# Equal edge chunks with the carried slot last in its row, weights folded first, tables built by GpSimd

### What is the reference?

```python
# x: (12500, 256) f32; src, dst: (200000,) int32, sorted by dst; H = 8 heads of DK = 32
k = (h @ Wk.T + bk).reshape(n, H, DK)
q = (h @ Wq.T + bq).reshape(n, H, DK)
v = (h @ Wv.T + bv).reshape(n, H, DK)
k = jnp.einsum('nhd,hde->nhe', k, rel_att)
v = jnp.einsum('nhd,hde->nhe', v, rel_msg)
score = jnp.einsum('ehd,ehd->eh', q[dst], k[src]) * rel_pri / sqrt_dk
m = jax.ops.segment_max(score, dst, num_segments=n)
ex = jnp.exp(score - m[dst])
z = jax.ops.segment_sum(ex, dst, num_segments=n)
attn = ex / z[dst]
agg = jax.ops.segment_sum(v[src] * attn[:, :, None], dst, num_segments=n)
trans = agg.reshape(n, 256) @ Wa.T + ba
alpha = jax.nn.sigmoid(skip)
h_out = trans * alpha + h * (1.0 - alpha)
# result = layernorm(x + h_out)
```

### Which lines change?

The 200000 edges are cut into J = 105 chunks of EC = 1905 edges instead of 104 of 1919 and one of 424. The lists are stored in DRAM as rows of C + 2 with F + 1 pads ahead of each chunk's edges, F = 14, and the carried slot is group F of partition 0 instead of group 0. VectorE's work on that slot moves with it. In the set-up, TensorE folds the weights without waiting for the tables; much of the tables, constants and fills goes from VectorE to GpSimd; the small bias loads are issued by ScalarE; the first two x tiles are loaded ahead of the padded lists. In the projection, the residual rows of the next tile are computed ahead of the present tile's sums. Some waits of VectorE on its own earlier steps are written out.

```diff
-    EC = C - 1
+    EC = -(-E // -(-E // (C - 1)))
     J = -(-E // EC)
+    F = C - 1 - EC
...
             for k, wm in enumerate((Wk, Wv, Wq, Wa)):
                 sp.dma_start(wl[:, k], wm.rearrange("(a p) i -> p a i", p=P)).then_inc(wts_in, 16)
-            for k, bm in enumerate((bk, bv, bq, ba)):     # and pcol, skc: now issued by ScalarE
...
             load_tile(Tile2(0, 0), 0)
             load_tile(Tile2(0, 1), STEP)
+            for pad, arr in ((dst_pad, dst), (src_pad, src)):
+                sp.dma_start(bass.AP(pad.tensor, RW + F + 1, [[RW, J - 2], [1, EC + 2]]),
+                             bass.AP(arr.tensor, EC - 1, [[EC, J - 2], [1, EC + 2]])).then_inc(pads_in, 16)
...
                 sp.wait_ge(carry_out, c.at(16))
-                sp.wait_ge(gat[c.slot][0], c.landed(32))
+                sp.wait_ge(gat[c.slot][F // 2], c.landed(16 * PAIRS[F // 2][1]))
-                sp.dma_start(kv[0:1, c.slot, 0, D:2 * D], bass.AP(acc_dram.tensor, row, [[WC, 1], [1, D]]))\
+                sp.dma_start(kv[0:1, c.slot, F, D:2 * D], bass.AP(acc_dram.tensor, row, [[WC, 1], [1, D]]))\
...
         def _(pool):
+            # index tables, table_b, gsel, nu2, codes, runs, yy, xr, ... with after() on GpSimd
+            after(pool.tensor_tensor(table_b[:, :, :], wide, bc(nu2[:, :], 1, G), ALU.add))
...
+            pool.memset(ys[:, :], -BIG).then_inc(tables, 1)
...
         def _(pe):
-            pe.wait_ge(tables, 1)
-            pe.wait_ge(wts_in, N_WTS)
-            pe.wait_ge(fold_in, 1)
+            pe.wait_ge(wts_in, 16 * 4)
+            pe.wait_ge(rel_in, 16 * 2 * HPB)
+            pe.wait_ge(ident_rdy, 1)
             for k in range(4):
+                pe.wait_ge(fold_in, k + 1)
...
         def _(act):
+            def tile(t, kv_here, q_here, x_next):
+                query_part(t, 0)
+                copy_xT(t.next().next())
+                store_res(t.next(), x_next)
+                query_part(t, 1)
+                store_tile(t, kv_here)
+                store_q(t, q_here)
...
+            def residual_rows(t):
                 v.wait_ge(x_in[t.par], t.landed())
                 v.wait_ge(res_out[t.par], t.landed())
                 v.scalar_tensor_tensor(out=res[:, t.par], in0=xt[:, t.par], scalar=skc[:, 4:5], in1=bc(ba_w[:, :], 1, 2),
                                        op0=ALU.mult, op1=ALU.add).then_inc(res_sum, 1)
+
+            def add_bias(t, ahead=True):
+                if ahead:
+                    residual_rows(t.next())
                 v.wait_ge(kv_mm, t.done(credit=2))
...
             def weigh(c, t):
                 if t == 0:
                     v.wait_ge(ex_rdy, c.at())
+                if t == F // 4:
                     v.wait_ge(carry_in, c.at(32))
...
             # VectorE's loop body
-                    settle(c, count[0])
-                    forward(c)
-                    multiply(n1, 0)
+                    seam = count[0]
+                    forward(c, seam)
+                    multiply(n1, 0, c, seam)
...
                     either(c)
-                    first_max(c)
                     top(c, c)
...
                     weigh(c, 0)
                     norm_b(c)
-                    first_weight(c, c)
                     norm_c(p, c)
...
                     scores(n1, 3)
+                    first_max(c)
                     weigh(c, 3)
+                    first_weight(c, c)
```

More of the change, by code:

```diff
@@ L80, in gnn_program @@
     assert SM <= 512
-    TAIL = 16 * (-(-(JX * EC + C + 16 - E) // 16))
-    EP = 2 + E + TAIL
+    RW = C + 2
+    L = E - (J - 1) * EC + 1
+    TAIL = 16 * (-(-(JX * RW - (J - 1) * RW - (F + 1 + L)) // 16))
+    EP = (J - 1) * RW + (F + 1 + L) + TAIL
+    T = TAIL // 16
+    assert J - 1 <= P
     NPAIR = -(-N // (2 * P))
@@ L226, in gnn_program @@
         wts_in = sem("wts_in")
+        rel_in = sem("rel_in")
+        bias_in = sem("bias_in")
+        ident_rdy = sem("ident_rdy")
+        tab_cp = sem("tab_cp")
+        cnt_rdy = sem("cnt_rdy")
         knots_in = sem("knots_in")
@@ L365, in _ @@
                     sp.dma_start(rfold[DK * q:DK * q + DK, k, :, DK * q:DK * q + DK],
[L366 to L382, removed]
+                                 rm.rearrange("(a q) d e -> q d a e", q=HPB)[q]).then_inc(rel_in, 16)
             def load_tile(t, base):
@@ L405, in load_chunk @@
             def load_chunk(c, s):
-                first = sp.value_load(base_i[0:1, bass.ds(s, 1)], min_val=0, max_val=EP - C - 2)
+                first = sp.value_load(base_i[0:1, bass.ds(s, 1)], min_val=0, max_val=EP - RW)
                 second = sp.snap(first + 1)
@@ L510, in _ @@
                                base=0, pattern=[[1, P]], channel_multiplier=-1).then_inc(consts, 1)
-            pool.memset(codes[:, :], 1.0).then_inc(consts, 1)
+            after(pool.memset(ident[:, :], 0.0))
+            pool.affine_select(out=ident[:, :], in_=ident[:, :], compare_op=ALU.not_equal, fill=1.0,
+                               base=0, pattern=[[-1, P]], channel_multiplier=1).then_inc(ident_rdy, 1)
+            pool.memset(zero_rows, 0.0).then_inc(zero_rdy, 1)
+            pool.memset(padi[:, 0:T], 1 << 20).then_inc(pad_tile, 1)
@@ new lines, in _ @@
+            pool.memset(padi[:, T:2 * T], 0).then_inc(pad_tile, 1)
+            after(pool.iota(grid[:, :], pattern=[[-1, G]], base=0, channel_multiplier=1,
+                            allow_small_or_imprecise_dtypes=True))
+            after(pool.iota(nu[:, :], pattern=[[-1, P]], base=P, channel_multiplier=0,
+                            allow_small_or_imprecise_dtypes=True))
+            after(pool.iota(pickr[:, 0:1], pattern=[[0, 1]], base=0, channel_multiplier=1,
+                            allow_small_or_imprecise_dtypes=True))
@@ new lines, in _ @@
+            for j in range(3):
+                after(pool.tensor_scalar(gsel[:, j], grid[:, :], float(j * G), None, ALU.is_equal))
+            after(pool.tensor_tensor(gsel[:, 1], gsel[:, 1], gsel[:, 2], ALU.add))
+            after(pool.tensor_scalar(gsel[:, 0], gsel[:, 0], 2.0, None, ALU.mult))
+            after(pool.tensor_tensor(nu2[:, :], nu[:, :], nu[:, :], ALU.mult))
+            after(pool.tensor_copy(nu_h[:, :], nu2[:, :]))
+            after(pool.tensor_tensor(nu2[:, :], nu2[:, :], nu_h[:, :], ALU.subtract))
@@ new lines, in _ @@
+            after(pool.tensor_scalar(nu2[:, :], nu2[:, :], -1.0, 1.0, ALU.mult, ALU.add))
+            after(pool.tensor_scalar(pickr[:, 1:2], pickr[:, 0:1], float(3 * G), -1.0, ALU.is_equal, ALU.mult))
+            after(pool.tensor_scalar(pickr[:, 2:3], pickr[:, 0:1], float(3 * G + 1), None, ALU.is_equal))
+            after(pool.tensor_scalar(nu2[:, :], nu2[:, :], pickr[:, 2:3], None, ALU.mult))
+            after(pool.tensor_scalar(nu_w, nu_h[:, :], pickr[:, 1:2], None, ALU.mult))
+            after(pool.tensor_tensor(nu2[:, :], nu2[:, :], nu_w, ALU.add))
@@ new lines, in _ @@
+            after(pool.tensor_tensor(wide, bc(nu[:, :], 1, G), bc(gsel[:, 0], 2, P), ALU.mult))
+            after(pool.tensor_tensor(wide, wide, bc(gsel[:, 1], 2, P), ALU.subtract))
+            after(pool.tensor_tensor(table_b[:, :, :], wide, bc(nu2[:, :], 1, G), ALU.add))
+            pool.wait_ge(ident_rdy, 1)
+            after(pool.tensor_copy(ident_b[:, :], ident[:, :]))
+            for of in (query_i, res_i, out_i, last_i, row_i):
+                after(pool.memset(of[0:1, 0:2], 0))
+            pool.wait_ge(consts, N_CONST)
@@ new lines, in _ @@
+            pool.wait_ge(tab_cp, 3)
+            after(pool.tensor_scalar(nb_t, iota_s, float(P), None, ALU.mult))
+            after(pool.tensor_tensor(nb_t, nb_t, tabs[:, 0], ALU.add))
+            after(pool.tensor_scalar(nb_t, nb_t, float(N), None, ALU.min))
+            after(pool.tensor_copy(base_i[0:1, :], tabs[0:1, 1]))
+            after(pool.tensor_scalar(query_i[0:1, 2:SM + 2], nb_t[0:1, :], float(QW), None, ALU.mult))
+            after(pool.tensor_scalar(res_i[0:1, 2:SM + 2], nb_t[0:1, :], float(D), None, ALU.mult))
@@ new lines, in _ @@
+            after(pool.tensor_scalar(base_t[0:1, :], nb_t[0:1, :], float(N - P), float(D), ALU.min, ALU.mult))
+            after(pool.tensor_copy(out_i[0:1, 2:SM + 2], base_t[0:1, :]))
+            after(pool.tensor_scalar(base_t[0:1, :], nb_t[0:1, :], float(2 * P - N), 0.0, ALU.add, ALU.max))
+            after(pool.tensor_scalar(last_i[0:1, 2:SM + 2], base_t[0:1, :], float(2 * P), float(D), ALU.min, ALU.mult))
+            after(pool.tensor_tensor(base_t[0:1, :], tabs[0:1, 2], nb_t[0:1, :], ALU.subtract))
@@ new lines, in _ @@
+            after(pool.tensor_scalar(base_t[0:1, :], base_t[0:1, :], 0.0, float(P - 1), ALU.max, ALU.min))
+            after(pool.tensor_scalar(row_i[0:1, 2:SM + 2], base_t[0:1, :], float(WC), None, ALU.mult))
+            after(pool.tensor_scalar(nbw_t[:, :], nb_t, float(P), None, ALU.add))
+            after(pool.memset(codes[:, :], 1.0))
+            after(pool.memset(runs[:, :, :], -BIG))
```

(123 more changed lines are left out.)

135 lines of the change are left out of this document (54 added, 81 removed).

### What did one profiled run look like?

One profiled execution on the slowest core, in us unless ns is written; L12 is line 12 of the kernel. 1 busy time (PEld: TensorE's weight loads), 2 busy tenths in 40 slices (PEclk: granted clock), 3 DMA queues, 4 the chain that ended last, 5 costly groups with the idle time before them and its releaser, 6 DMA issues.

```text
span 3038.7 us, 54798 instructions
## 1 busy us (share of the span) xinstructions
PE 2493.1 (82%) x12807; PEld 1673.9 (55%) x12807; DVE 2179.7 (72%) x4912; ACT 1088.8 (36%) x3217; POOL 1642.0 (54%) x1673
## 2 busy tenths in 40 slices
PE   4877868888888888888888888888888888888875
PEld 3444435565555555555556555555556555555543
DVE  5555557777777777777777777777777777777754
ACT  1222223334333333334333433333333333343332
POOL 0000037766666665666666666666666666666552
PEclk9999978888888888888888888888888888888876
DMA  3555567766666666666666666666666666666675
GB/s 101 195 193 194 196 198 229 213 207 203 197 191 198 203 206 190 195 208 198 200 192 199 208 201 185 204 200 201 194 195 203 206 196 192 202 202 204 185 153 106
DMA packets 300607, 588.18 MB, mean 194 GB/s; under 512 B 73205, under 2 KB 182369, under 8 KB 300545
## 3 DMA queue, kind: packets, MB, share of 16 engines
q0 software_dynamic: 132000, 432.64, 49.8%
q1 hardware_dynamic: 128609, 97.58, 10.4%
q10 hardware_dynamic: 39984, 57.81, 5.4%
HBM read 486.15 MB, written 103.45 MB: 194 GB/s over the span
## 4 chain that ended last, share of the span: by engine, by line
PE 41%; issue 25%; DVE 18%; ACT 8%; DMA 5%; DVEq 1%; POOL 1%; ACTq 1%; SPq 0%; POOLq 0%
PE bank L682 14%; PE bank L657 12%; DVE prod L1160 8%; PE bank L586 3%; DMA kv<-x 3%; PE bank L699 2%; PE bank L643 2%; PE bank L627 2%; ACT scratch L890 2%; PE bank L590 2%; PE bank L700 2%; ACT onehot L857 2%; ACT tT L882 1%; DMA z_first<-sum_rows 1%; DVE ln L1269 1%
## 5 line engine op out<-in xcount | busy, mean ns | idle before, releaser
L530 POOL DMA_INDIRECT kv<-kv_rows,src_l x1650 | 1636.6, 992 | 1358.4 <-PE bank L682 527.9
L657 PE MATMUL bank<-qs,onehotT 128*128 128x256 bf16 x4923 | 777.8, 304 | 281.4 <-DVE prod L1160 281.4
L682 PE MATMUL bank<-kv,onehot 128*128 128x264 f32 x3240 | 942.8, 440 | 45.1 <-DVE kv L1252 45.0
L682 PEld LDWEIGHTS bank<-kv,onehot 128*128 128x128 f32 x3240 | 673.3, 220 | 186.0 <-issue 68.3
L657 PEld LDWEIGHTS bank<-qs,onehotT 128*128 128x128 bf16 x4923 | 477.0, 106 | 468.7 <-DVE prod L1160 307.0
L1160 DVE TENSOR_TENSOR prod<-kv,bank 128x512 f32<-128x512 f32 x872 | 561.9, 646 | 31.7 <-PE bank L657 27.7
L1242 DVE TENSOR_TENSOR kv<-kv 128x1024 f32<-128x1024 f32 (+1 forms) x432 | 497.1, 1151 | 32.3 <-DMA z_first<-sum_rows 32.3
L1167 DVE TENSOR_REDUCE score<-prod 128x32 f32<-128x1024 f32 (+1 forms) x436 | 501.8, 1151 | 3.9
L857 ACT ACTIVATE onehot<-bank 128x512 f32<-128x512 f32 (+1 forms) x432 | 242.7, 562 | 305.2 <-PE bank L627 305.2
L866 ACT ACTIVATE onehotT<-bank 128x512 bf16<-128x512 f32 (+1 forms) x440 | 237.6, 566 | 141.9 <-PE bank L643 141.9
L904 ACT ACTIVATE yy<-yy,ln 128x256 f32<-128x256 f32 x110 | 66.0, 600 | 610.5 <-DVE ln L1277 610.5
(11 more groups left out here) (191 smaller groups left out, 2223.0 us busy)
## 6 DMA issues: line engine op xcount, KB each, us to landing
kv<-kv_rows,src_l POOLq DMA_INDIRECT x1650, 4.0
kv_rows<-kv ACTq DMA_DIRECT2D x49, 512.0 KB, 2.8
qs<-q_rows SPq DMA_DIRECT2D x111, 192.0 KB
q_rows<-kv ACTq DMA_DIRECT2D x49, 384.0 KB, 2.6
sum_rows<-acc SPq DMA_DIRECT2D x108, 132.0 KB, 3.5
result<-yy SPq DMA_DIRECT2D x110, 128.0 KB
last_rows<-yy SPq DMA_DIRECT2D x110, 128.0 KB
xr<-res_rows SPq DMA_DIRECT2D x108, 128.0 KB, 3.5
```

The lines of the kernel that those rows point to most:

```text
L530: pool.indirect_dma_start(out=kv[:, c.slot, g, 0:2 * D], out_offset=None, in_=kv_dram, in_offset=bass.IndirectOffsetOnAxis(ap=src_l[:, c.s ...
L657: last = nc.tensor.matmul(ps_q[(k.slot * NQ + q) % 3][:, (g - g0) * D:(g - g0 + 1) * D], onehotT[:, k.slot, g], qs[:, k.slot, part], start ...
L682: last = nc.tensor.matmul(ps_agg[:, 0:WC], onehot[:, g], kv[:, c.slot, g, D:D + WC], start=(g == 0), stop=(g == G - 1))
```

### How fast was the old version?

| what | value |
|---|---|
| median of 3 runs | 3043.17 us (3042.45 to 3047.42) |
| the profiled execution's own time | 3040.43 us |
| its span in the profile | 3038.7 us |
| granted TensorE clock, mean | 0.852 of full speed |
| TensorE matmul busy | 2493.1 us (82%) |
| VectorE busy | 2179.7 us (72%) |
| GpSimd busy | 1642.0 us (54%) |
| ScalarE busy | 1088.8 us (36%) |
| DMA | 588.18 MB, mean 194 GB/s |
| chain that ended last | PE 41%, issue 25%, DVE 18%, ACT 8%, DMA 5% |

### What happened to the run time?

Faster: a run takes 5.7% less time than it did.

| what | before | after |
|---|---|---|
| median | 3044.74 us (3042.45 to 3047.42) | 2872.73 us (2871.49 to 2873.44) |
| ratio | | 0.9434, 95% interval 0.9418 to 0.9451 |
| span in the profile | 3038.7 us | 2870.9 us |
| granted TensorE clock, mean | 0.852 | 0.853 |
| chunks run | 108 | 105 |

The kernel is 5.7% faster, near the forecast of 2890 us. Three of the four terms are not those of the forecast, and one has the other sign.

What follows compares the result with a forecast made beforehand. Set-up was taken as bound by a serial chain, the projection by TensorE's waits for x tiles, the loop by 108 chunks of 23.8 us. Sum: 3043 - 24 - 50 - 71 - 8 = 2890 us, range 2855 to 2965.

Steps and rivals of the forecast that it cites:

- The missing turn: Edge loop: chunks of 1905 edges leave no repeated chunk, so 35 turns do and 71 us go; chance 0.75.
- The projection: Projection stage: residual rows made one tile ahead let x loads go out earlier, taking back 50 of TensorE's 65.6 us idle.
- The set-up: Set-up chain: table work moves from VectorE to GpSimd, so TensorE folds from about 16 us, not 40.07; 24 us less.
- The carried slot: Edge loop: moving the waits for carried normaliser and first weight to the chunk's end gives back perhaps 8 us.
- within a chunk little changes: Edge loop: work inside each chunk stays nearly the same, apart from perhaps 8 us for the moved waits.

### Why was the prediction right, and which of its steps were not?

The forecast was 2890 us, 2855 to 2965; 2872.73 us was measured. Its sum of -153 us stands beside -167.8 us in the spans. That they are so near is in part luck: the set-up came out 44 us worse than forecast, the projection 32 us and the end of the loop 26 us better.

**The missing turn: right, 71 us forecast, 70.5 us found.** The prediction read 108 chunks where 200000 edges make 105, took it that a chunk spanned 128 nodes and was run twice, and gave 0.75 to chunks of 1905 edges having no repeat. 105 chunks ran. With the chunk size alone changed in the kernel before, 105 ran too and it took 2959.47 us, with the loop 80.2 us shorter: 3 x 23.5 = 70.5 us, and some 10 us of slow chunks at the end. With one turn put back in the changed kernel it took 84 us more, 70.5 of them for three chunks at the rate of the middle of the loop. The chance was won narrowly: in the reference's `dst`, with its default seed, the widest chunk of 1905 edges has 127 between its first and last node, where 128 makes it run twice. The forecast's 23.8 us a chunk was a mean that held the slow end; 23.5 us is the rate without it.

**The projection: right mechanism, 50 us forecast, 82.0 us found.** With a tile's residual rows made one tile ahead, its buffer comes free earlier; the prediction took back three quarters of TensorE's 65.6 us of waiting for x tiles and held that stores would compete for the rest. The mis-sized term is that quarter: the whole wait went. TensorE was busy in every microsecond from 100 to 300 us, with DMA at 257 GB/s instead of 199 between 150 and 200 us. The mean duration of the two projection matmuls also fell, from 622 to 602 ns and from 393 to 380 ns, at a granted clock of 1.00 (2.4 GHz) where 0.91 to 1.00 was granted before; with 8 of each a tile that is 0.26 us, 13 us in 48 tiles, and the prediction had no term for it. With the old order of VectorE's and ScalarE's steps put back alone, the kernel took 2953.51 us, its span 78.4 us longer, about what the wait and the matmuls give together (65.6 + 13 us). The 82.0 us are counted from the first store, which the new order puts off; from the third tile on it is 73.6 us.

**The set-up: wrong, 24 us saved were forecast, 20.2 us were lost.** The step that failed is "The change moves that work to GpSimd, off this chain, so folding should begin at about 16 us: 24 us less", where the work is VectorE's building of the tables. Folding did begin early, at 12.7 us, and the first tile's transposes ran at 24.5 us instead of 48.4: the 24 us were there. But the sum stopped at the fold and left out what the projection needs two tiles later, the third x tile, whose load shares SyncE's queue with the edge lists' copies. The change had made each copy from 16 rows of 50 KB into 103 rows of 7.6 KB. One DMA engine of 16 served them, at 26 GB/s from 30 to 50 us, SyncE sat 8.9 and 29.0 us in the two issues, and TensorE waited 42.4 us for the third x tile, which it reached at 75.8 us instead of 64.0. Measured at the first store the loss is 20.2 us, of which 8.4 us is ScalarE's new order, which stores the first tile only behind the third one's transposes; at the third tile it is 11.8 us. With the same rows sent as 96 and 7, the issues took under 0.9 us each, the first store came at 36.0 us instead of 77.8 (57.6 before the change), and the kernel took 2830.20 us, 42 us under the changed kernel. By the Trainium skill, page "DMA: Bandwidth & Descriptors", section "Why a DMA increments its semaphore by 16 and not by 1", a transfer issued by SyncE runs on the largest number of engines up to 16 that divides the slowest dimension of both its source and its destination. The trace agrees: 103 is prime, and 6.1% of 16 engines were busy; with 96 and 7 rows 76.7% were, from 9 to 20 us.

**The carried slot: 8 us forecast, 34 us found, and in the wrong place.** The failed words are "so at the loop's start". The prediction read VectorE's 32.3 us of waiting for the carried normaliser, in five places, as waits at the start of the loop, and took 8 us for moving that slot to the end of its chunk. A window on the same view puts all five into the last chunks, the last four of which took 29.5 to 33.7 us each instead of 23.5; of TensorE's 45.0 us of waiting for the first weight 31.8 lie there too. Pads behind the edge list all name node 0, so chunks of pads gather one row 1920 times, 8.6 us from issue to landing against 4.0 us in the middle of the loop; the carried sums go through DRAM beside that, their stores landed after 6.4 us, and VectorE waited for them. With the pads of the kernel before pointing at different rows the gathers landed in 4.1 us and the stores in 3.5 us, the wait was gone, and the last weight came 33.2 us earlier (ratio 0.9886). In the changed kernel two things take this away: fewer chunks run beside such gathers, as three chunks are gone (some 10 us; with the chunk size alone VectorE still waited 22.0 us), and the wait comes at the end of the chunk (with it early again VectorE waits 17.6 us instead of 2.0, and the kernel takes 2889.08 us, 16 more). In the middle of the loop a chunk takes 23.48 us instead of 23.51: "within a chunk little changes" held, and the moved steps and the written-out waits cost nothing that can be seen.

The main causes of the measured 5.7% are thus the projection's order (82.0 us counted by stores, 78.4 us when it alone is put back) and the lost turn (70.5 us), with the quicker end (34 us) third and a loss of 20.2 us in the set-up against them. What stays open: with one more turn and the late wait, one chunk still took 37.4 us, while gathers landed after 16.5 us in the median, and the two behind it 24.1 and 23.3 us; why the gathers were slowest there, no run shows.

### What carries over to other kernels?

Follow a shortened chain to the next thing that it needs, here the load in another engine's queue, and look at each transfer that the diff reshapes, above all at the number of rows in its slowest dimension. Where a total wait stands in a few places, ask the trace when they were before a cause is named. And padding is work: a chunk more than needed costs a full chunk, rounding up makes it three, and gathers whose indices are all alike landed later than real ones. Before a forecast that came true is trusted, compare its terms one by one: here three of four were off, and they made up for one another.

### What did the runs show of the hardware?

- A copy from DRAM to DRAM of 103 rows of 7.6 KB ran on one engine (6.1% of 16 busy) at 26 GB/s from 30 to 50 us, and its issue held SyncE for 29.0 us; as 96 and 7 rows the issues took 0.56 to 0.84 us. As 16 rows of 50 KB, in the kernel before, they took 0.57 and 0.65 us.
- Indirect gathers of 128 rows took 8.6 us in the median to land where nearly all the indices were the same and 4.1 us where they differed, with the same bytes.
- From 150 to 200 us the projection was granted a mean clock of 1.00 (2.4 GHz throughout) with TensorE busy all the time, 0.97 in the kernel before with it busy for 38.28 us of the 50, and again 1.00 with the old order put back and 40.41 us of the 50.
